# Two graph layers in split float32: weights at byte 64 modulo 128, transposed inputs at 0, and no short matmuls of zeros

## The edit

Tensors are declared in another order, which moves where they begin: W goes to 64 modulo 128, and xT, x2 and x3 to 0. h, s3, g and adj keep their places modulo 128. The 30 matmuls of zeros are left out.

```diff
-SEAM = 64
...
-        w_hi, w_lo = pair("w", [P, 4, KF, F])
         adj_hi, adj_lo = pair("adj", [P, RING, T, N])
         x1_hi, x1_lo = pair("x1", [P, T, F])
         s2_hi, s2_lo = pair("s2", [P, T, F])
+        xT_hi, xT_lo = pair("xT", [P, T, KF, P])
+        x2_hi, x2_lo = pair("x2", [P, KF, N])
+        x3_hi, x3_lo = pair("x3", [P, KF, N])
         inv_rows = sb("inv_rows", [P, T], F32)
         std1 = sb("std1", [P, T], F32)
-        xT_hi, xT_lo = pair("xT", [P, T, KF, P])
+        w_hi, w_lo = pair("w", [P, 4, KF, F])
         g_hi, g_lo = pair("g", [P, KF, N])
-        x2_hi, x2_lo = pair("x2", [P, KF, N])
-        x3_hi, x3_lo = pair("x3", [P, KF, N])
         s3_hi, s3_lo = pair("s3", [P, T, F])
         h_hi, h_lo = pair("h", [P, T, H_ROW])
...
-            def seam(bank):
-                pe.matmul(bank[:, 0:SEAM], zeros[:, 0:P], zeros[:, 0:SEAM], start=True, stop=True)
...
                     if reader is not None:
                         pe.wait_ge(reader, at(read, T, j + 1))
-                        if j == 0:
-                            seam(banks[0])
...
             def p6(old, reader, read):
                 def ready(j):
                     pe.wait_ge(reader, at(read, T, j + 1))
-                    if j == 0:
-                        seam(bank_b[0])
```

## The program it belongs to

```python
# layer 0
h = x @ W0 + b0
x = layernorm(x + (adj @ h) / adj.sum(-1, keepdims=True))
# layer 1
r = relu(adj @ (x @ W1) + b1)
r = relu(adj @ (r @ W2) + b2)
x = layernorm(x + adj @ (r @ W3) + b3)
```

## Where the time went without the edit

| | before |
|---|---|
| median of 3 runs, us | 551.56 (550.57 to 553.27) |
| the profiled execution: time, its span, us | 553.69, 551.9 |
| TensorE busy | 537.5 us, 97% of the span, 3,696 matmuls |
| TensorE's share of the chain that ended last | 93% |
| VectorE, ScalarE, GpSimd busy | 63%, 56%, 38% |
| matmuls of zeros with 64 columns (L248) | 30, mean 196 ns |
| granted TensorE clock, mean | 0.996 |

### Its profile

The page is one execution under the profiler, slowest core; times in us unless marked ns, Lnnn a source line. Parts: engine busy times, 40 slices in busy tenths (PEclk is TensorE's granted clock), DMA queues, the critical chain, the costliest instruction groups (busy, mean ns, idle before and its releaser), DMA issues.

```text
span 551.9 us, 10683 instructions
## 1 busy us (share of the span) xinstructions
PE 537.5 (97%) x3696; PEld 496.1 (90%) x3696; DVE 349.3 (63%) x1034; ACT 307.4 (56%) x757; POOL 207.6 (38%) x223
## 2 busy tenths in 40 slices
PE   7799999999999999999999999999999999999996
PEld 6678998989899898998989899898999989899885
DVE  5675674756657475674756657475665757657455
ACT  4456546566555656655566554756655566553632
POOL 1654509053170714509063270814508062261000
PEclk9999999999999999999999999999999999999999
DMA  7730070521607034070512507043070612500002
GB/s 238 245 146 2 1 268 1 183 86 43 224 0 259 7 99 167 0 266 0 192 74 57 209 0 266 0 126 140 9 257 0 220 47 64 203 2 39 1 1 77
DMA packets 15287, 58.23 MB, mean 106 GB/s; under 512 B 1953, under 2 KB 2721, under 8 KB 13473
## 3 DMA queue, kind: packets, MB, share of 16 engines
q1 hardware_dynamic: 15264, 57.94, 29.2%
HBM read 49.55 MB, written 8.39 MB: 105 GB/s over the span
## 4 chain that ended last, share of the span: by engine, by line
PE 93%; DVE 3%; DMA 2%; ACT 1%; issue 0%; SPq 0%; DVEq 0%
PE bank_a L167 16%; PE bank_a L169 16%; PE bank_a L168 16%; PE bank_b L167 15%; PE bank_b L168 15%; PE bank_b L169 15%; DMA xT_raw<-in_xT 2%; DVE xT_lo L606 0%; DVE x_lo L606 0%; DVE v L655 0%; DVE x L662 0%; DVE stats L666 0%; DVE h_lo L606 0%; ACT x_hi L510 0%; ACT xT_hi L434 0%
## 5 line engine op out<-in xcount | busy, mean ns | idle before, releaser
L807 POOL TENSOR_TENSOR adj_lo<-adj_raw,adj_hi 128x512 fp32r<-128x512 f32 x56 | 70.8, 1296 | 269.2 <-ACT adj_hi L434 269.2
L606 DVE TENSOR_TENSOR x_lo<-bank_a,x_hi 128x512 fp32r<-128x512 f32 x64 | 44.3, 692 | 68.8 <-ACT bank_a L512 68.8
L167 PE MATMUL bank_b<-h_hi,adj_hi 128*128 128x256 f32 (+1 forms) x256 | 71.6, 280 | 3.3 <-DVE h_lo L606 2.6
L167 PE MATMUL bank_b<-s_hi,adj_hi 128*128 128x256 f32 x256 | 70.9, 277 | 0.9 <-DVE s_lo L606 0.9
L487 ACT ACTIVATE std<-moments,eps_col 128x1 f32<-128x1 f32 x64 | 18.9, 295 | 94.6 <-DVE moments L674 94.6
L169 PE MATMUL bank_b<-h_hi,adj_lo 128*128 128x256 f32 (+1 forms) x256 | 71.3, 279 | 0.0
L168 PE MATMUL bank_b<-h_lo,adj_hi 128*128 128x256 f32 (+1 forms) x256 | 71.3, 279 | 0.0
L169 PE MATMUL bank_b<-s_hi,adj_lo 128*128 128x256 f32 x256 | 70.9, 277 | 0.0
L168 PE MATMUL bank_b<-s_lo,adj_hi 128*128 128x256 f32 x256 | 70.8, 277 | 0.0
L510 ACT ACTIVATE x_hi<-bank_a,b_col 128x512 fp32r<-128x512 f32 x64 | 43.8, 684 | 21.6 <-PE bank_a L169 20.4
L794 POOL TENSOR_TENSOR x1b<-x,b_all 128x256 f32<-128x256 f32 x64 | 46.3, 759 | 17.2 <-DVE x L662 17.2
(11 more groups left out here) (97 smaller groups left out, 1608.5 us busy)
## 6 DMA issues: line engine op xcount, KB each, us to landing
adj_raw<-in_adjT SPq DMA_DIRECT2D x30, 512.0 KB, 5.4
adj_rows<-in_adj SPq DMA_DIRECT2D x14, 1024.0 KB, 9.4
x_raw<-in_x SPq DMA_DIRECT2D x16, 512.0 KB, 7.4
xT_raw<-in_xT SPq DMA_DIRECT2D x15, 512.0 KB, 6.6
out_y<-y SPq DMA_DIRECT2D x15, 512.0 KB, 2.9
w_raw<-in_w SPq DMA_DIRECT2D x4, 256.0 KB, 5.8
adj_rows<-in_adjT SPq DMA_DIRECT2D x2, 512.0 KB, 8.4
xT_raw<-in_xT SPq DMA_DIRECT2D x2, 256.0 KB, 4.4
```

Source lines behind the costliest of these rows:

```text
L167: pe.matmul(acc, st[0], mv[0], start=start, stop=False)
L606: return dve.tensor_tensor(lo, full, hi.bitcast(F32), ALU.subtract)
L807: pool.tensor_tensor(adj_lo[:, s, k, :], raw[:, k, :], adj_hi[:, s, k, :].bitcast(F32), ALU.subtract).then_inc(adj_split, 1)
```

## A guess before measuring

TensorE, busy 97% of the span, was taken to set the time. 551.6 us less 3.6 for the zeros gave 548.0, or 549.6 with a slow p6 in every step; forecast 548.6 us, range 546.9 to 556.0.

## Measured

The kernel now needs 1.3% more time.

| | before | after |
|---|---|---|
| median, us | 551.12 (550.57 to 553.27, 4 runs) | 559.94 (557.50 to 560.51, 4 runs) |
| ratio, 95% interval | | 1.0127 (1.0093 to 1.0161) |
| span of the profiled execution, us | 551.9 | 558.7 |
| matmuls | 3,696 | 3,666 |
| granted TensorE clock, mean | 0.996 | 0.996 |

The account below looks back on a forecast made before the run.

Parts of the forecast that it names:

- What a matmul of zeros costs: Between p2 and p6, 0.46 us would become 0.34: 0.12 us per short matmul, 3.6 us for 30, all on the path.
- p0, p4 and p1 should carry on at p7's pace of 0.113: From p7 to p0, with all 256-column operands placed alike, no seam would remain, so these products would keep 0.113 us a matmul.
- The sum: Whole kernel: 551.6 - 3.6 = 548.0 us with no slow p6, 549.6 with one in every step; forecast 548.6.
- 1.6 us for a slow p6: At p2 to p6, p6 might run at 0.118 us a matmul: 0.11 us back in each of 15 steps.
- up to 0.4 us: The p4 near the kernel's end, at 0.118 us a matmul, and what follows it may gain this much.
- The reason given for the zeros: Zeros prevent the change from 0.1135 to 0.118 us when the moving operand goes from 64 to 0; equal places remove that seam.
- The rival: Pace 0.118 from p2 to p6 persists: 168 matmuls a step lose 0.0045 us, 11.3 us, ending 559.3; slower by over 0.5%: 0.22.

## Looking back

### Why the prediction was wrong

**The main cause of the measured outcome.** (p0 to p7 are the eight products of a graph; a step of the loop runs p5, p2, p6, p3, p7, p0, p4, p1. Paces are distances between matmul starts.) The new places of the tensors made the kernel slower, not the missing matmuls of zeros: with the places changed and the zeros kept it took 1.0172 times the time of before, with the zeros left out and the places kept 1.0018 times. What the new places do is to give every stream of 256 columns the same arrangement, moving operand at 64 and stationary one at 0 (bytes modulo 128). Such a stream showed no pace of its own in these runs. It took 0.1177 us a matmul or 0.1133, according to what ran ahead of it. Behind p2, the product with 512 columns, it is entered at 0.1177, and in the changed kernel no stream behind it brought the fast pace back, so p6, p7, p0, p4 and p1 all ran at 0.1177: 0.49 us more a step, 6.9 us over the loop. The number that shows the handing on from p7 to p0, p4 and p1: when only xT was put back to 64, so that p0 alone was arranged otherwise, p4 and p1 right behind it fell to 0.1133 us with their operands untouched, and the kernel took 555.89 us instead of 559.94 (1.0059 times before instead of 1.0127).

**What stays open: why p7 is slow in the changed kernel.** p7 is 0.21 of the 0.49 us. It may take the slow pace from p6 through p3. But W is the stationary operand of p3 too, so in p3, whose moving operand g lies at 64, the change moved the stationary one from 0 to 64. With W alone moved and the zeros kept, p7 ran at 0.1177 us behind such a p3, while p1, right behind a p4 with both operands at 64, ran at 0.1133. In every kernel with W at 64 p7 was slow, and in none of them was p6 fast, so no run tells the two causes apart.

**What a matmul of zeros costs: right in place, mis-sized in effect.** The prediction took 0.12 us for each of the 30, 3.6 us in all. At the start of p6 exactly this went away (0.46 to 0.34 us between the last start of p2 and the second of p6). But it was counted as a saving on top of an unchanged fast pace. With the slow p6 and p0 of the changed kernel set against it, zeros and p6 went from 2.84 to 2.82 us and zeros and p0 from 2.87 to 2.83: 0.06 us a step, 0.9 us in 15 steps, instead of 3.6.

**"p0, p4 and p1 should carry on at p7's pace of 0.113": the step that failed.** They did carry on at p7's pace, but that pace was 0.1177. The prediction treated p7 as fast whatever came ahead of it, since it was fast in the loop of the kernel before. In the old places p7 had its pace from p6, through the 12 matmuls of p3: with the zeros kept p6 ran at 0.1135 and p7 at 0.1133, and with only the zeros left out p6 ran at 0.1179 and p7 at 0.1177. In the changed kernel p6 was slow too, and p3 had W at 64 besides. The sum had 1.6 us for a slow p6; it lacked p7, p4 and p1, 0.53 us a step, and p0, which at 0.118 gave back 0.08 of the 0.12 us saved there. The up to 0.4 us that the prediction hoped for at the end of the kernel didn't come either: the p4 there kept 0.1175 us a matmul (0.1179 before) and the p7 behind it 0.118.

**The reason given for the zeros: right only behind a fast p7.** The prediction said that going from 64 to 0 in the moving operand makes the stream slow, that the zeros prevent this, and that equal places would remove it. In the old places with zeros ahead of p6 only, so that p7 was fast, p0, p4 and p1 were indeed slow, and the step took 33.26 us instead of 32.97. But the same crossing from p7 to p0, without zeros, gave 0.1142 us behind a slow p7 and 0.118 behind a fast one. So the crossing reverses the pace in these two cases, rather than always spoiling it, and with the zeros left out in the old places it was the way back to the fast one. Giving all streams the same arrangement took that way back out.

**The rival had it.** The way to the other side, the slow pace entered at p2 to p6 and carried through p3 into p7, p0, p4 and p1, was forecast to end at 559.3 us, outside the stated range up to 556.0; the measured median is 559.94. All its paces came; that p3 is what carried the slow one into p7 of the changed kernel isn't shown. Its evidence was in the trace: at the end of the kernel before, a p7 behind p5 was slow, and a p4 and the p7 behind it were slow for all their 36 matmuls. Slower by over 0.5% got a chance of 0.22 only, though the prediction named nothing in the trace that would reset the pace between streams arranged alike.

### What to carry to other kernels

Where TensorE sets the time, divide the distance between the first starts of two products by the number of matmuls between them, for each product: a difference of 4% (0.1133 to 0.1177 us) is invisible in the durations of records, which stayed at 0.28 us, and hardly visible in the busy share (97 to 98%), and here it decided the outcome. Don't give all streams the same arrangement for tidiness: the relative place of the moving and the stationary operand modulo 128 bytes is a parameter to be measured, in its sequence with its neighbours and not product by product. And before a small piece that seems to do nothing (a short matmul of zeros) is removed along with a second edit, run each edit alone: here one cost 1.7% and the other 0.2%, and the effects don't add up.

### What the runs showed of the hardware

Matmuls of 256 columns in float32r, with a mean granted clock of 0.995 to 1.0 in the profiled executions and thus at the level of 2.4 GHz, showed three steady distances between starts: 0.1133, 0.1177 and 0.1200 us.

Fast stands for 0.1133 us and slow for 0.1177 to 0.118; where nothing else is said, the stream stands directly behind the one named.

| stream (moving on stationary) | entered from | pace, us |
|---|---|---|
| 64 on 64 | zeros; slow 64 on 0; 64 on 64 | 0.120 |
| 0 on 0 | zeros; 0 on 0 | 0.119 to 0.120 |
| 64 on 0 | fast 0 on 64; fast 64 on 0; 64 on 64 | 0.1133 |
| 64 on 0 | slow 0 on 64; slow 64 on 0; 0 on 0; 512 columns of p2 | 0.1177 |
| 64 on 0 (p7) | p3 with W at 0, behind a fast p6 | 0.1133 |
| 64 on 0 (p7) | p3 with W at 0, behind a slow or a 0-on-0 p6 | 0.1177 |
| 64 on 0 (p7) | p3 with W at 64, behind a slow or a 64-on-64 p6 | 0.1177 |
| 0 on 64 | slow 64 on 0 | 0.1142, then 0.1133 |
| 0 on 64 | fast 0 on 64 | 0.1133 |
| 0 on 64 | slow 0 on 64 | 0.118 |
| 0 on 64 | fast 64 on 0 through zeros | 0.12 for five, then 0.1133 |
| 0 on 64 | 512 columns of p2 through zeros | 0.1135 |
| 0 on 64 | fast 64 on 0 with nothing between; 512 columns of p2 | 0.118 |

In the changed kernel the slow pace held in all 168 matmuls of 256 columns of a step and in every step, so it isn't a start-up cost. The mechanism inside TensorE wasn't found; a pace that depends on how two read streams meet is an argument that fits the table, and no run shows it.

The Trainium skill, in "TensorE: Matmul & The Clock Gate", section "Step-by-step: what each phase is for", says that the engine has two independent SBUF read ports and that loading the next weights doesn't take read bandwidth from the running matmul. Whether read bandwidth is what a slow stream loses, no run shows. What the runs do show is that the stationary side isn't without effect on the stream: moving only the stationary tensors xT, x2 and x3 put p4 from 0.1133 to 0.1200 us a matmul.

The Trainium skill, in "TensorE: Matmul & The Clock Gate", section "Wait — 56ns, not 53.3ns?", has the distance of warm matmuls back to back as the columns divided by 2.4 GHz plus about 2.5 ns; estimates by it are 109.2 ns for 256 columns and 215.8 for 512. The traces lie above both: at 256 columns the fast pace is 113.3 ns, 4 ns more than the estimate, and the pace with both operands at the same place 120.0, 11 ns more; the 512 columns of p2 have 226.7 ns (5.44 us for 24), 11 ns more as well, and both operands of p2, adj and x1, begin at 0. So at 256 columns the excess went by the places and by what ran ahead; whether it depends on the number of columns, these runs don't show.
